# A masked attention kernel on eight cores: VectorE sums five pairs of probability tiles, all denominators share one PSUM bank, the last sums are moved in two parts

## The chip, the cores and the metric

The kernel runs on the 8 cores of one Trainium2 chip, one program on all of them, each with its own 1024 rows. The metric is the device time of the slowest core in microseconds (us), the median over runs. A profile of one execution shows the slowest core; its engines are called PE (TensorE's matmuls), PEld (its weight loads), DVE (VectorE), ACT (ScalarE), POOL (GpSimd) and SP (SyncE).

## The reference

```python
def ref(item_embs, entity_embs, adj, W, a):          # 8192 rows, 8192 entities, 64 features
    Wh = item_embs @ W
    We = entity_embs @ W
    scores = (Wh @ a[:F_out, 0])[:, None] + (We @ a[F_out:, 0])[None, :]
    e = jnp.where(scores > 0, scores, 0.2 * scores)
    e = jnp.where(adj > 0, e, NEG_BIG)
    attention = jax.nn.softmax(e, axis=1)
    return jax.nn.elu(attention @ entity_embs + item_embs)
x = _layernorm(x + ref(x, entity_embs, adj, W, a))
```

So each row needs a numerator of 64 features (its probabilities times the entities) and one denominator (the sum of its probabilities), then an elementwise tail.

## The kernel before

A core's 1024 rows lie along the free axis, in two halves of 512. The entities lie on the partitions, 127 to a tile, 65 tiles in all (numbered 0 to 64). The tiles are cut into five segments of 2, 11, 12, 16 and 24 tiles (`SEGMENTS`), which begin at tiles 0, 2, 13, 25 and 41. Each segment has its own guard, a per-row offset that keeps the exponentials in range, made from the largest code over all of the segment's tiles, so all tiles of a segment must be loaded and coded before its guard.

What is done with a tile, and where:
- POOL's queue loads it (`PIECES`, line 383, cut at the multiples of 5, the segments' ends and `CUTS`); all loads are issued at the start and land one after the other.
- DVE turns it into codes (line 776) and takes the running maximum in pairs (792, 800); the guard follows (812 to 820). Its steps are spread over the tiles of the segment before.
- PE makes the scores in one of three slots of the PSUM tensor `z` (577), and for the first `ROW_TILES[s]` tiles of a segment it also adds the guard by a product with the row `beta_row` (583). For the other tiles SP copies that row into the mask (360).
- `ON_ACT` gives the share of tiles whose exponential is made by ACT alone: a relu into the slot ahead of the scores (412) and the exponential (419). For the others DVE does the first half (834) and ACT the exponential (422).
- PE multiplies the probabilities by the entities into `acc` (`weigh`, 597: per tile two halves of 512 columns, on two column groups), and, a pair of tiles at a time, by a column of ones into `acc_den` (`add_up`, 613: four products, on four column groups, one row each). PE's order is: score two tiles, weigh the two before, add up that pair. A product of 32-bit operands is two instructions in the trace, so `weigh` of two tiles reads x8 and `add_up` of a pair x8.
- In the last segment 7 of 12 pairs (`ADDED_PAIRS`) aren't added up by PE. POOL issues accumulating DMAs (390, 394), one for each of the 14 tiles, into three sums, and at the end PE multiplies those by ones (`add_up_sums`, 623).

At the end of every segment ACT copies `acc` and `acc_den` to SBUF (442, 449), PE turns both with an identity matrix (639, 630) and ACT keeps the turned ones (453, 455). In the last segment DVE joins the four earlier denominators (`join_dens`, 895 to 899), scales and joins the numerators (903, 908, 914), and after the last tile comes the tail: `turn_den`, five small steps on DVE (948 to 954), the numerators (957, 958, 962), then ELU and the norm.

## Time and profile before

| | |
|---|---|
| median of 3 runs | 198.13 us (197.84 to 198.24) |
| the profiled execution | 198.25 us |
| its span, slowest core (core 4) | 196.7 us; the eight cores 194.5 to 196.7 us |
| busy share of the span | PE 76%, DVE 68%, ACT 68%, PEld 21%, POOL 16% |
| chain that ended last | PE 52%, DVE 12%, issue 12%, DMA 12%, ACT 9% |

The span runs from the first to the last instruction of the program on that core. The profiled execution took 198.25 us, 1.55 us more than its span. Shares of busy time are averages over stages with different limits, so what follows is read by stage.

### The profile page before, as it was taken

How to read it: one execution, taken by the hardware profiler on the slowest of the kernel's cores; microseconds unless marked ns; L12 is line 12 of the kernel's file. 1: busy time of each engine (PE TensorE's matmuls, PEld its weight loads, DVE VectorE, ACT ScalarE, POOL GpSimd, SP SyncE). 2: the span in 40 equal slices, each digit the busy share in tenths (PEclk: the TensorE clock that was granted, in tenths of full speed). 3: DMA queues.
4: the chain of work that ended last, by engine and by line, in shares of the span. 5: the costliest groups of instructions: out<-in, count | busy, mean ns of one | idle time of the engine just before them, and what ended most of it. 6: DMA issues, size and time to landing. Idle time of an engine off the chain costs nothing.

```text
span 196.7 us, 2876 instructions; the slowest of 8 cores (194.5 to 196.7 us)
## 1 busy us (share of the span) xinstructions
PE 150.3 (76%) x789; PEld 41.7 (21%) x789; DVE 133.0 (68%) x257; ACT 133.2 (68%) x142; POOL 31.7 (16%) x49
## 2 busy tenths in 40 slices
PE   1404350259999789999999999899999989999700
PEld 0103100111232222232221322232232212322200
DVE  3287669659992799987893968734234598970493
ACT  3003224066979799886999998899799979893210
POOL 7920000000000000000000000000577834500000
PEclk9999999999999999999999999999999999999975
DMA  3999999999999999999999700001559998990001
GB/s 46 204 176 174 172 165 238 227 181 177 170 175 172 177 163 182 172 172 171 176 182 175 133 7 0 0 0 13 212 161 196 197 197 162 198 177 0 3 2 53
DMA packets 5442, 27.33 MB, mean 139 GB/s; under 512 B 856, under 2 KB 946, under 8 KB 4018
## 3 DMA queue, kind: packets, MB, share of 16 engines
q0 software_dynamic: 4464, 24.38, 69.0%
q1 hardware_dynamic: 818, 2.76, 5.4%
q8 instruction: 7, 0.11, 0.2%
q14 instruction: 9, 0.07, 0.2%
q10 hardware_dynamic: 144, 0.00, 0.0%
HBM read 36.49 MB, written 0.26 MB: 187 GB/s over the span
## 4 chain that ended last, share of the span: by engine, by line
PE 52%; DVE 12%; issue 12%; DMA 12%; ACT 9%; POOL 1%; DVEq 1%; ACTq 0%; POOLq 0%
PE acc L597 22%; PE z L577 12%; DMA mask<-adj 12%; PE acc_den L613 10%; ACT z L412 3%; PE z L583 3%; ACT probs L419 2%; DVE largest L792 2%; PE z L549 1%; DVE largest L800 1%; PE z L630 1%; DVE probs L834 1%; ACT probs L422 1%; DVE mask L776 1%; ACT beta_row L435 1%
## 5 line engine op out<-in xcount | busy, mean ns | idle before, releaser
L412 ACT ACTIVATE z<-s_row,t 128x1024 f32<-128x1024 f32 x46 | 51.3, 1114 | 8.9 <-DVE t_max L812 5.8
L597 PE MATMUL acc<-probs,ent_sb 128*64 128x512 f32 x204 | 52.7, 626 | 0.7 <-ACT probs L422 0.7
L419 ACT ACTIVATE probs<-z,t 128x1024 f32<-128x1024 f32 x38 | 41.5, 1106 | 8.3 <-PE z L577 4.3
L577 PE MATMUL z<-mask,score_weights 128*128 128x512 bf16 x130 | 38.6, 396 | 3.3 <-ACT beta_row L435 2.5
L776 DVE TENSOR_SCALAR mask<-mask,w_col 128x1024 bf16<-128x1024 bf16 x65 | 28.5, 481 | 4.8 <-DMA mask<-adj 4.3
L792 DVE TENSOR_TENSOR largest<-largest,mask 128x2048 bf16<-128x2048 bf16 (+1 forms) x24 | 28.7, 1196 | 0.3 <-DVE mask L776 0.2
L834 DVE SCALAR_TENSOR_TENSOR probs<-s_row,t_neg,z 128x1024 f32<-128x1024 f32 x13 | 16.6, 1280 | 16.9 <-PE z L577 15.4
L613 PE MATMUL acc_den<-probs,ones 128*1 128x512 f32 x188 | 25.8, 596 | 0.0
L390 POOL DMA_DIRECT2D mask<-mask x3 | 1.7, 555 | 129.3 <-ACT mask L419 127.6
L422 ACT ACTIVATE probs<-probs,t_col 128x1024 f32<-128x1024 f32 x13 | 14.9, 1143 | 6.1 <-DVE probs L834 6.1
L597 PEld LDWEIGHTS acc<-probs,ent_sb 128*64 128x64 f32 x204 | 12.2, 138 | 25.1 <-issue 24.8
L577 PEld LDWEIGHTS z<-mask,score_weights 128*128 128x128 bf16 x130 | 9.1, 98 | 34.0 <-issue 31.1
L549 PE MATMUL z<-ident_bf,largest 128*128 128x128 bf16 x40 | 3.8, 253 | 13.6 <-DVE largest L800 13.6
L597 PE MATMUL acc<-mask,ent_sb 128*64 128x512 f32 x56 | 13.9, 607 | 0.0
L834 DVE SCALAR_TENSOR_TENSOR mask<-s_row,t_neg,z 128x1024 f32<-128x1024 f32 x6 | 7.7, 1276 | 7.9 <-PE z L583 7.2
L379 POOL TENSOR_TENSOR largest<-largest,ent_sb 128x320 f32<-128x320 f32 x11 | 12.9, 1174 | 0.0
L464 ACT ACTIVATE s_row<-z 128x1024 f32<-128x1024 f32 x1 | 1.0, 1023 | 15.0 <-PE z L533 15.0
L812 DVE TENSOR_REDUCE t_max<-z 128x8 f32<-128x1024 f32 x5 | 6.1, 1225 | 5.1 <-PE z L549 5.1
L383 POOL DMA_DIRECT2D mask<-adj x17 | 9.2, 624 | 0.3 <-issue 0.3
L419 ACT ACTIVATE mask<-z,t 128x1024 f32<-128x1024 f32 x8 | 8.8, 1097 | 0.6 <-PE z L577 0.6
L583 PE MATMUL z<-beta_row,ones_bf 1*128 1x512 bf16 x40 | 8.6, 428 | 0.0
L422 ACT ACTIVATE mask<-mask,t_col 128x1024 f32<-128x1024 f32 x6 | 6.9, 1143 | 1.4 <-DVE mask L834 1.3
(116 smaller groups left out, 121.1 us busy)
## 6 DMA issues: line engine op xcount, KB each, us to landing
mask<-adj POOLq DMA_DIRECT2D x9, 1280.0 KB, 68.8
mask<-mask POOLq DMA_DIRECT2D x10, 512.0 KB, 4.9
mask<-adj POOLq DMA_DIRECT2D x3, 768.0 KB, 27.2
mask<-probs POOLq DMA_DIRECT2D x4, 512.0 KB, 7.5
mask<-adj POOLq DMA_DIRECT2D x3, 512.0 KB, 32.9
ent_sb<-ent SPq DMA_DIRECT2D x1, 1280.0 KB, 14.8
mask<-adj POOLq DMA_DIRECT2D x1, 1024.0 KB, 76.5
ent_sb<-ent SPq DMA_DIRECT2D x1, 800.0 KB, 7.4
```

Source lines behind the costliest of these rows:

```text
L379: nc.gpsimd.tensor_tensor(ent_parts, before, ent_sb[:, k:k + CHUNK, :], ALU.add).then_inc(ent_added, 1)
L383: pool.dma_start(mask[:, at:end, :], adj[c, :, i:i + end - at, :]).then_inc(adj_in[q], 16)
L412: nc.scalar.activation(scores(u % Z_SLOTS), s8_row[:], ACT.Relu, bias=t_8[:, k:k + 1]).then_inc(relu_made, 1)
L419: ins = nc.scalar.activation(probs_of(k), scores(slot), ACT.Exp, bias=t_2[:, k:k + 1])
L422: ins = nc.scalar.activation(probs_of(k), probs_of(k), ACT.Exp, bias=t_col[:, k:k + 1])
L577: mm = pe.matmul(z[:, slot, half], score_weights[:], mask[:, k, half_cols(half)], start=not BY_ACT[k], stop=True, skip_group_check=True)
L583: mm = pe.matmul(z[:, slot, half], ones_bf[at:at + 1, :], beta_row[at:at + 1, s % 2, :], start=False, stop=True, skip_group_check=True)
L597: mm = pe.matmul(acc[half * F:(half + 1) * F, :], ent_sb[:, k, :], probs_of(k)[:, half_cols(half)], start=(k == FIRST[s]), stop=(k == FIRS ...
L613: mm = pe.matmul(acc_den[at:at + 1, :], ones[:, 0:1], probs_of(q)[:, half_cols(half)], start=(PAIR[q] == FIRST_ADDED_UP[s]), stop=True, sk ...
L776: nc.vector.tensor_scalar(mask[:, k, :], mask[:, k, :], 0.0, w_col[:, k:k + 1], ALU.is_gt, ALU.mult).then_inc(code_made, 1)
L792: nc.vector.tensor_tensor(to, before, mask[:, first:last + 1], ALU.max).then_inc(largest_made, 1)
L834: nc.vector.scalar_tensor_tensor(out=probs_of(k), in0=s8_row[:], scalar=t_neg8[:, k:k + 1], in1=scores(Z_OF[k]), op0=ALU.max, op1=ALU.add) ...
```

## The change

- `acc_den` is one bank for the whole kernel. A product with `pick[:, s, :]` (five columns, ones in column s) takes the place of the product with one column of ones, so segment s adds to row s of each column group and the bank isn't emptied between segments. The four `turn_den` and four copies of it (449, 455) in the middle go; the one at the end becomes a product with the 10-column `den_pick`, which also adds the two parities of tiles.
- `SUMMED_PAIRS`: pairs 0, 5 and 6 of segment 3 and pairs 9 and 10 of segment 4 aren't added up by PE. DVE adds their tiles, one `tensor_tensor` of 128x1024 for each tile but the first of a segment (8 in all), three tiles late (`SUM_LAG`), and `add_up_sums` takes five sums in place of three.
- `join_dens` becomes `count_no_edge`, one small step; the rest of it joins the tail, which reads all five rows at once.
- The last copy and turn of `acc` are made in two parts, and the tail's halves are cut to match.
- Tables: `ON_ACT` moves one tile of segment 1 and two of segment 4 from ACT alone to DVE with ACT; `ROW_TILES` gives segment 2 two more tiles with the row product and segment 4 four fewer; the loads get more `CUTS`, and the second part of the entity tables is looked at one tile later (`T_AT`). The ring of probability slots is dealt out by least recent use.

```diff
-ON_ACT = [0.36, 0.97, 0.7, 0.75, 0.52]
+ON_ACT = [0.46, 0.82, 0.7, 0.75, 0.42]
-ROW_TILES = [2, 5, 4, 3, 6]
+ROW_TILES = [2, 5, 6, 3, 2]
-T_AT = [0, 17]
+T_AT = [0, 18]
-CUTS = [18, 25]
-ENT_AFTER_PIECE = [0, 2]
+CUTS = [8, 16, 18, 23, 25, 27]
+ENT_AFTER_PIECE = [0, 3]
+SUMMED_PAIRS = [[], [], [], [0, 5, 6], [9, 10]]
+SUM_LAG = 3
...
             def add_up(k):
...
-                if pair[0] == FIRST[s] and s > 0:
-                    pe.wait_ge(den_evicted, s)
...
-                        mm = pe.matmul(acc_den[at:at + 1, :], ones[:, 0:1], probs_of(q)[:, half_cols(half)],
-                                       start=(PAIR[q] == FIRST_ADDED_UP[s]), stop=True, skip_group_check=True)
+                        mm = pe.matmul(acc_den[at:at + S, :], pick[:, s, :], probs_of(q)[:, half_cols(half)],
+                                       start=(PAIR[q] == 0), stop=True, skip_group_check=True)
...
-            def turn_den(s, slot):
-
-                pe.wait_ge(den_evicted, s + 1)
+            def turn_den(slot):
+
+                pe.wait_ge(den_evicted, 1)
                 for c in range(CB):
-                    mm = pe.matmul(z[:, slot, 1, c * P:(c + 1) * P], den_sb[:, c * P:(c + 1) * P], ident[:],
-                                   start=(c == 0), stop=(c == CB - 1), is_transpose=True)
...
+                    mm = pe.matmul(z[:, slot, 1, c * HALVES * S:(c + 1) * HALVES * S], den_sb[:, c * P:(c + 1) * P],
+                                   den_pick[:].rearrange("p h s -> p (h s)"), start=(c == 0), stop=(c == CB - 1))
+                mm.then_inc(last_den_turned, 1)
...
+            def sum_probs(k):
+
+                if k == FIRST_SUMMED[SEG[k]]:
+                    return
+                dve.wait_ge(probs_made, k + 1)
+                to, before = p_sums[SUM_OF[k]], p_sums[SUM_OF[k]]
+                if PAIR[k] == PAIR[FIRST_SUMMED[SEG[k]]]:
+                    before = probs_of(k - 1)
+                elif SUMS_MADE[k] > 1:
+                    dve.wait_ge(summed, SUMS_MADE[k] - 1)
+                nc.vector.tensor_tensor(to, before, probs_of(k), ALU.add).then_inc(summed, 1)
...
-            def join_dens():
-
+            def count_no_edge():
+
+                nc.vector.tensor_scalar(den_seg[:, S], no_edge[:], float(M), None, ALU.mult)
                 dve.wait_ge(scale_made, 1)
                 dve.wait_ge(sums_kept, S - 1)
...
-                then(nc.vector.tensor_tensor(to, parts[:, :, :, 0:HALVES], parts[:, :, :, HALVES:4], ALU.add))
-                then(nc.vector.tensor_tensor(den_seg[:, 0:S - 1], den_seg[:, 0:S - 1], scale[:, 0:S - 1], ALU.mult))
-                then(nc.vector.tensor_reduce(den[:], den_seg[:, 0:S - 1].rearrange("p s b -> p b s"), AX_X, ALU.add))
```

How this moves the instructions is seen at three places. The first is PE in the last tiles of segment 3 and the first of segment 4, from the turn of segment 4's `largest` on; before, it stands so:

```order
L549 MATMUL z<-ident_bf,largest 128x128 x8
L577 MATMUL z<-mask,score_weights 128x512 x4
L597 MATMUL acc<-probs,ent_sb 64x512 x4
L613 MATMUL acc_den<-probs,ones 1x512 x4
L557 MATMUL z<-ident_bf,beta 32x128 x8
L577 MATMUL z<-mask,score_weights 128x512 x4
L597 MATMUL acc<-probs,ent_sb 64x512 x4
L613 MATMUL acc_den<-probs,ones 1x512 x4
```

And after:

```order
L582 MATMUL z<-ident_bf,largest 128x128 x8
L610 MATMUL z<-mask,score_weights 128x512 x4
L630 MATMUL acc<-probs,ent_sb 64x512 x4
L590 MATMUL z<-ident_bf,beta 32x128 x8
L610 MATMUL z<-mask,score_weights 128x512 x4
L630 MATMUL acc<-probs,ent_sb 64x512 x4
```

Both pairs (5 and 6 of segment 3) have lost their four products with the ones. At the same place on DVE, between the guard's last step and segment 4's first tiles, there stands after:

```order
L862 TENSOR_SCALAR beta<-guard_b 128x8
L890 TENSOR_TENSOR mask<-mask,probs 128x1024 x2
L876 SCALAR_TENSOR_TENSOR probs<-s_row,t_neg,z 128x1024
L890 TENSOR_TENSOR mask<-mask,probs 128x1024 x2
L876 SCALAR_TENSOR_TENSOR mask<-s_row,t_neg,z 128x1024
```

Before there was only the third of these rows between the guard and the small steps of `join_guards`; the four sums stand around it now, and tile 42 has come to DVE. The last place is the end of PE's work, from the score of tile 64 on, before:

```order
L577 MATMUL z<-mask,score_weights 128x512 x2
L597 MATMUL acc<-mask,ent_sb 64x512 x2
L613 MATMUL acc_den<-mask,ones 1x512 x4
L623 MATMUL acc_den<-mask,ones 1x512 x6
L613 MATMUL acc_den<-probs,ones 1x512 x4
L597 MATMUL acc<-probs,ent_sb 64x512 x2
L630 MATMUL z<-ident,den_sb 128x128 x4
```

And after:

```order
L610 MATMUL z<-mask,score_weights 128x512 x2
L630 MATMUL acc<-mask,ent_sb 64x512 x2
L657 MATMUL acc_den<-mask,pick 5x512 x10
L644 MATMUL acc_den<-mask,pick 5x512 x4
L630 MATMUL acc<-mask,ent_sb 64x512 x2
L664 MATMUL z<-den_pick,den_sb 128x10 x4
```

The add-up of pair 10 is gone here (that of pair 9 a few rows earlier), ten products with the sums stand where six were, and the turn has 10 columns where it had 128.

## Rows read from the trace of the kernel before

**Rows 1.** Busy us by stretch: PE, PEld, DVE, ACT, POOL; clock, DMA share, GB/s

```profile
45.00:63.50 18.50, 18.50 (x93) 4.52 (x91) 14.41 (x20) 15.13 (x17) 0.00 (x0) 1.00 1.02 174
63.50:88.80 25.30, 22.72 (x134) 6.47 (x131) 21.58 (x42) 22.30 (x25) 0.00 (x0) 1.00 1.02 173
88.80:126.40 37.60, 36.61 (x204) 8.95 (x205) 29.85 (x45) 34.16 (x36) 0.00 (x0) 1.00 0.63 109
126.40:139.20 12.80, 12.80 (x80) 3.55 (x80) 4.60 (x13) 11.58 (x12) 1.22 (x2) 1.00 0.06 9
139.20:179.80 40.60, 39.57 (x190) 10.46 (x190) 24.72 (x31) 35.98 (x38) 20.61 (x25) 1.00 0.85 180
```

**Rows 2.** Chain that ended last: start, length in us, engine, tile, line

```profile
110.85 0.58 PE z L630 x4
...
118.09 0.97 PE z L577 x4
119.06 1.87 PE acc L597 x8
120.93 0.97 PE acc_den L613 x8
...
135.28 0.32 PE z L583 x2
...
183.33 0.60 PE z L630 x4
```

**Rows 3.** Timeline of ACT (start, length, line; idle before and its releaser)

```profile
150.13 1.11 ACT L412 ACTIVATE z<-s_row,t 128x1024 f32<-128x1024 f32 x1
...
153.21 1.11 ACT L412 ACTIVATE z<-s_row,t 128x1024 f32<-128x1024 f32 x1
...
159.66 1.15 ACT L422 ACTIVATE probs<-probs,t_col 128x1024 f32<-128x1024 f32 x1 [1.12 <-DVE probs L834]
```

**Rows 4.** Timeline of DVE at the start

```profile
22.65 1.28 DVE L776 TENSOR_SCALAR mask<-mask,w_col 128x1024 bf16<-128x1024 bf16 x3
26.26 0.88 DVE L776 TENSOR_SCALAR mask<-mask,w_col 128x1024 bf16<-128x1024 bf16 x2 [2.34 <-DMA mask<-adj]
...
31.32 0.87 DVE L776 TENSOR_SCALAR mask<-mask,w_col 128x1024 bf16<-128x1024 bf16 x2
```

**Rows 5.** Issues of the loads on POOL's queue, from the timeline

```profile
2.02 9.17 POOL L383 DMA_DIRECT2D mask<-adj  x17 [0.25 <-issue]
```

**Rows 6.** The load of tiles 10 to 12: issues by size, us to landing

```profile
mask<-adj POOLq DMA_DIRECT2D x1, 768.0 KB, 27.2
```

**Rows 7.** Timeline of DVE in segments 3 and 4

```profile
106.65 1.28 DVE L834 SCALAR_TENSOR_TENSOR probs<-s_row,t_neg,z 128x1024 f32<-128x1024 f32 x1 [3.25 <-PE z L577]
...
155.96 1.50 DVE L896 TENSOR_TENSOR den_seg<-den_seg,scale 128x32 f32<-128x32 f32 x1
...
165.49 3.38 DVE L908 TENSOR_TENSOR mask<-mask 128x512 f32<-128x512 f32 x2
...
169.99 0.68 DVE L908 TENSOR_TENSOR mask<-mask 128x512 f32<-128x512 f32 x1
```

**Rows 8.** Groups by line and shape: DVE's product of the sums' shape

```profile
L720 DVE TENSOR_TENSOR largest<-ent_sb,wa 128x1024 f32<-128x1024 f32 x3 | 3.7, 1222 | 3.3 <-DMA ent_sb<-ent 3.2
```

**Rows 9.** Busy time by stretch while the accumulating DMAs run (columns as in the first group)

```profile
144.00:146.00 2.00, 2.00 (x14) 1.02 (x10) 1.15 (x1) 1.77 (x2) 2.00 (x3) 1.00 0.65 262
...
164.00:166.00 2.00, 2.00 (x12) 0.49 (x16) 1.71 (x2) 2.00 (x3) 1.51 (x2) 1.00 0.57 109
...
174.00:176.00 2.00, 2.00 (x10) 0.51 (x8) 1.60 (x3) 2.00 (x3) 0.00 (x0) 1.00 1.10 211
176.00:178.00 2.00, 2.00 (x14) 0.42 (x14) 0.00 (x1) 1.86 (x2) 0.00 (x0) 1.00 0.22 41
```

**Rows 10.** Timeline of POOL and its last accumulating DMA's issue

```profile
144.77 0.93 POOL L394 DMA_DIRECT2D mask<-mask  x1
...
169.58 0.86 POOL L394 DMA_DIRECT2D mask<-mask  x1 [0.43 <-issue]
```

More of the change, by code:

```diff
@@ L207, in build_program @@
         p_sums = [mask[:, at:at + 2].bitcast(F32).rearrange("p t n -> p (t n)")
-                  for at in range(SUM_BASE, SUM_BASE + 2 * ACCUMULATORS, 2)]
+                  for at in range(SUM_BASE, LATE_BASE, 2)]
         h, e_h, y, res = (spare(q) for q in range(4))
@@ L255, in build_program @@
         probs_used = sem("probs_used")
-        den_added = [sem(f"den_added{q}") for q in range(ACCUMULATORS)]
+        den_added = [sem(f"den_added{q}") for q in range(ADDING_SUMS)]
+        summed = sem("summed")
         den_evicted = sem("den_evicted")
@@ L279, in stretch, with in_part, blocks_of @@
             return columns.rearrange("p (b o) -> p b o", o=1).broadcast_to([P, RB, width])
-        def in_part(part):
-            return slice(part * CB, (part + 1) * CB)
+        def in_part(rows, part):
+            by_half = rows.rearrange("p (h c) f -> p h c f", h=HALVES)
+            return by_half[:, :, part * CB // 2:(part + 1) * CB // 2]
+        def blocks_of(part):
+            return [h * CB + c for h in range(HALVES) for c in range(part * CB // 2, (part + 1) * CB // 2)]
         def half_cols(half):
@@ L336, in wait_probs_free @@
                 for q in [q for q in ADDED if PAIR[q] == before]:
-                    n = ADDED.index(q)
-                    engine.wait_ge(den_added[n % ACCUMULATORS], 16 * (n // ACCUMULATORS + 1))
+                    engine.wait_ge(den_added[SUM_OF[q]], 16 * (TURN[q] + 1))
+                last_summed = [q for q in SUMMED if PAIR[q] == before][-1:]
+                for q in last_summed:
+                    engine.wait_ge(summed, SUMS_MADE[q])
         @block.sync
@@ L441, in evict_acc, with evict_den @@
                     act.wait_ge(sums_turned, s)
-                nc.scalar.activation(acc_sb[:], acc[:], ACT.Copy).then_inc(acc_evicted, 1)
-            def evict_den(s):
-                act.wait_ge(probs_used, PAIR[FIRST[s + 1] - 1] + 1)
-                if s > 0:
-                    act.wait_ge(sums_turned, s)
+                parts = 1 if s + 1 < S else 2
+                for part in range(parts):
+                    columns = slice(part * BANK // parts, (part + 1) * BANK // parts)
+                    nc.scalar.activation(acc_sb[:, columns], acc[:, columns], ACT.Copy).then_inc(acc_evicted, 1)
+            def evict_den():
+                act.wait_ge(probs_used, PAIR[KT - 1] + 1)
                 nc.scalar.activation(den_sb[:], acc_den[:], ACT.Copy).then_inc(den_evicted, 1)
@@ L649, in weigh_until @@
                 for k in range(weighed_tiles, end):
-                    if ENDS_PAIR[k] and k not in ADDED:
+                    if ENDS_PAIR[k] and k not in ADDED + SUMMED:
                         add_up(k)
@@ L916, in join_no_edge @@
                 ins.then_inc(num_made, 1)
-            joins = [(join_dens, ())] + [(scale_num, (s,)) for s in range(S - 1)] + [(join_num, (s,)) for s in range(1, S - 1)]
+            joins = [(count_no_edge, ())] + [(scale_num, (s,)) for s in range(S - 1)] + [(join_num, (s,)) for s in range(1, S - 1)]
             joins += [(join_no_edge, (first,)) for first in range(0, RB, CB)]
@@ L941, in _ @@
                     step(*where)
+            for k in range(KT - SUM_LAG, KT):
+                if k in SUMMED:
+                    sum_probs(k)
             for step, where in joins:
@@ L958, in _ @@
             then(nc.vector.tensor_tensor(num, num, x_sb[:], ALU.add))
-            dve.wait_ge(sums_turned, S)
-            for b in range(RB):
-                at = b % CB * P + b // CB * F
-                ins = nc.vector.scalar_tensor_tensor(out=h[:, b, :], in0=z[:, last, 0, at:at + F], scalar=scale[:, S - 1, b:b + 1],
-                                                     in1=num[:, b, :], op0=ALU.mult, op1=ALU.add)
-                if b % CB == CB - 1:
-                    ins.then_inc(h_made, 1)
+            for part in range(2):
+                dve.wait_ge(sums_turned, S + part)
+                for b in blocks_of(part):
+                    at = b % CB * P + b // CB * F
+                    ins = nc.vector.scalar_tensor_tensor(out=h[:, b, :], in0=z[:, (last + part) % Z_SLOTS, 0, at:at + F],
+                                                         scalar=scale[:, S - 1, b:b + 1], in1=num[:, b, :],
+                                                         op0=ALU.mult, op1=ALU.add)
+                ins.then_inc(h_made, 1)
             var, rstd = (stat[:, q, :] for q in range(2))
@@ L979, in _ @@
                 dve.wait_ge(tail_step, tail_steps + part + 1)
-                for b in range(part * CB, (part + 1) * CB):
+                for b in blocks_of(part):
                     ins = nc.vector.bn_stats(out=half_stats[:, b, :], in_=y[:, b, :])
```

147 lines of the change are left out of this document (87 added, 60 removed).

## Prediction

> **What bounds the kernel now.** I read the busy time by stretch first. From 45 us to the end of the matmuls TensorE is busy nearly all the time: 18.50 of 18.50 us in segment 1, 36.61 of 37.60 in segment 3, 12.80 of 12.80 and 39.57 of 40.60 in segment 4 [rows 1]. Only the stretch from 63.5 to 88.8 is slack (22.72 of 25.30), where DVE codes the tiles of segment 3 and is busy 21.58 us. So from 88.8 us on, work taken from PE is worth its length until another engine is met, and the next is close: ACT is busy 34.16 of 37.60 us in segment 3 and 35.98 of 40.60 in segment 4 [rows 1]. The chain of work then gives PE's unit prices, since its pieces stand back to back: scores of two tiles 0.97 us, weighing them 1.87, adding up their pair 0.97, the row product 0.32, the turn of the denominators 0.58 [rows 2]. A pair costs PE 3.81 us with its add-up and 2.84 without. ACT's price for a pair of which one tile comes by way of DVE is the distance of two relus, 153.21 - 150.13 = 3.08 us [rows 3]. With an add-up PE is the slower, without one ACT is. That is the point on which the size hangs: the change takes add-ups from PE and must not run into ACT.
>
> **The change part by part**, up to the last score, as seen by PE.
>
> *Start.* DVE waits 2.34 us at 26.26 for the load of tiles 5 to 9 [rows 4]. Loads land one after the other, so with a cut at 8 tiles 5 to 7 are there some two tiles' time sooner, and DVE can go on as soon as tile 4 is done (22.65 + 1.28 = 23.9 us). The gain would be 2.2 us, but two steps later it needs tile 10, coded from about 31.7 us now (the second of the pair at 31.32, [rows 4]). Its load is the fourth of 17 that take 9.17 us to issue, so it is issued at about 2.02 + 3 x 0.59 = 3.8 us [rows 5] and lands 27.2 us later [rows 6], at 31.0. So DVE can gain 0.65 us there, not 2.2. I take -0.65, with 0 and -2.2 as ends.
>
> *Denominators in one bank.* Four turns in the middle go, one each in segments 1 to 4: -0.58 each [rows 2]. ACT loses four copies of 128x512 and four small ones; it gains nothing that I count, but it needs that room below. The products with five columns in place of one go to the same four column groups; I cost them at nothing. The bound above, if the groups no longer ran side by side, is the last rival. The wait of each segment's first add-up on the emptied bank goes too; nothing waited there. The ring's new order frees tile 47 from the add-up of segment 3's last pair, which is long done by then.
>
> *Pairs summed by DVE.* In segment 3 pair 0 is taken out between 88.8 and 126.4 (-0.97), pairs 5 and 6 between 126.4 and 139.2 (-1.94); in segment 4 pairs 9 and 10 (-1.94). The order of the two programs shows no other product moved with them.
>
> *Row products.* Segment 2 gets two more (+0.64), segment 4 four fewer (-1.28) at 0.32 [rows 2]. Segment 4's tile 43 now relies on the copied row, which SP can issue only once the guard's row is made. Before, tile 47 was the first; both the guard and tile 43 move forward with PE, so I count no wait, and if the copy is late PE stops at tile 43.
>
> *DVE's side.* The trace has no sum of two 128x1024 probability tiles. The nearest is the product of the same shape and type, 1.22 us [rows 8]; the scaling of 128x512 without company took 0.68, twice that is 1.36 [rows 7]. I take 1.22: 8 sums are 9.8 us, three more first halves (1.28 each, [rows 7]) 3.8 us. In segment 3 one sum stands behind tile 28's first half, before which DVE idled 3.25 us [rows 7], so there is cover. The four around the guard of segment 4 fall where DVE was busy 4.60 of 12.80 us [rows 1]: 4.9 us of sums and 1.28 for tile 42 leave about 2 us. Queued behind them is tile 42's first half, for which ACT's exponential waits; that is the tightest place. `join_dens` goes, and with it a step that took 1.50 us [rows 7], behind which tile 53's first half came late and let ACT idle 1.12 us at 159.66 [rows 3]; for PE I take 0.7 us of that back.
>
> *How far ACT allows it.* In 88.8 to 126.4 PE loses 0.97 + 0.58 = 1.55 us and had 0.99 us idle; ACT was idle 37.60 - 34.16 = 3.4 us and loses a copy. I take -1.5. Between 139.2 and 179.8 PE loses 1.94 + 1.28 + 0.58 = 3.8 us; ACT, idle 4.6 us, loses a relu of 1.1. It has room if its waits shrink with PE's. I take -3.8 - 0.7 = -4.5, with -1.9 (ACT keeps 3.9 us of its waits) and -5.6 as ends.
>
> *The end.* Ten products with the sums in place of six are one more round of the four column groups than now, at most a pair's 0.97, on the shared groups about +0.87. The last of DVE's sums (tile 62) is behind tile 63's first half and two other sums: started 1.0 us after the score of tiles 62 and 63 begins, 1.28 + 3 x 1.3 later, so 6.2 us. PE arrives there at 0.97 + 1.87 + 0.54 + 1.01 = 4.4 us and has eight other products of 1.9 us first: 6.3 us. It just fits; 0.1 us of cover. The last turn is 0.60 now [rows 2]. With 10 columns it streams a twelfth, but an ordinary 32-bit product takes two instructions where the turn took one. Between 0.3 and 1.1 us; I take 0.6. By the Trainium skill, "TensorE: Matmul & The Clock Gate", section "LDWEIGHTS (loading the stationary operand)", a load takes its columns divided by 1.2 GHz, so 8 loads of 128 columns would be an estimated 0.85 us, and the sum 0.25 us worse. DVE's tail has one small step fewer, about -0.2 with the wider first step counted, and the two-part move of `acc` shortens nothing, because `acc` isn't what DVE waits for there: -0.1 for all of it.
>
> **The sum.** To 63.5 us: -0.65 - 0.58 = -1.2. To 88.8: +0.64 - 0.58 = +0.1. To 126.4: -1.5. To 139.2: -1.94. To 179.8: -4.5. Then +0.87 and -0.1. Together -8.3 us against the profiled execution's 198.25, so 189.95; that execution lies 0.1 us above the median of 198.13, so I forecast 189.8 us.
>
> **The rivals.**
>
> *ACT sets the pace.* Where pairs have no add-up, 3.08 us stand against 2.84 [rows 2, 3], and after the change more pairs have none. If ACT keeps its waits, 2.6 us less come from segment 4 and 0.9 less from segment 3: 189.8 + 3.5 = 193.3. For it: the pace of 3.08 us. Against it: two relus fewer in segment 4, and tiles 53 and 54 both by way of DVE.
>
> *The accumulating DMAs set the end.* They keep the DMA engines full: seven between their start behind the issue at 144.77 [rows 10] and 165.1, at share 1.0 until the share falls to 0.57 in 164 to 166 [rows 9], 19.6 us, so 2.8 us each; four more until about 176.4. PE comes for the sums at 179.8, 3.4 us later. PE will come 9 us earlier; tile 44's probabilities, with which the run of eleven starts, come 4.5 us (PE's lead at tile 43) and four row products (1.3) earlier, so the run starts at about 139.7 in place of 145.5. Then 7 x 2.8 = 19.6 and 4 x 2.7 = 10.8 end at 170.1, against PE at 170.8. Cover 0.7 us. If the run starts 2 us later, PE waits 1.3 us: 191.1; if each add also takes 0.1 more, 192.2.
>
> *DVE's sums are late.* The join of 128x512 took 1.69 us (3.38 for two) while POOL worked and 0.68 when it didn't [rows 7]: POOL's last issue is at 169.58 [rows 10]. If the last three sums fell into such company they would take 3 x 3.4 us and end 6.5 us later: 196.3. If only their issue gaps are larger, 0.5 to 1.5 us: 191. Against it: POOL's last add is issued some 8 us before these sums. This rests on the rows; the rule, in "GPSIMD Engine Reference", section "8. Key points" of the Trainium skill, says that GpSimd contends with DVE instructions with two SBUF inputs, and by that rule, the trace agrees.
>
> *More than I count.* The start gains 2.2 us and PE's waits vanish: 189.8 - 1.5 - 1.1 = 187.2.
>
> *Slower.* The five-column product no longer runs four to a time but two, as the 64-column one does (1.87 for four, [rows 2]). Then each of 21 add-ups and 2.5 rounds of sums costs 0.9 more: +21 us, 211 us. It decides from 0.97 + 8.3 / 23.5 = 1.32 us a pair. For it: no row has five rows out. Against it: the group is picked by where the product starts, and five columns fit where one did.
>
> **How the numbers follow.** Forecast 0.48 (188.5 to 191.2), ACT's pace 0.18, DMAs 0.14, late sums 0.08, more than I count 0.07, slower 0.03; 0.02 is left for no change, by any mishap that eats 8 us. The range reaches from the larger gain's end to past ACT's, 186.8 to 193.8, and leaves the long-sum and slower cases out. A measurement here tells 0.2% from no change: faster 0.95, same 0.01, slower 0.04.
>
> **What the next profile would show.** The five-wide add-up at 0.97 us a pair; the guard of segment 4 turned at about 123.8 us instead of 126.4 (-2.6), tile 43 scored at about 134.7; PE at the products with the sums at 170.8, without a wait there on DVE or a DMA; ACT busy over 0.9 from 120 us on; two-tile sums of 1.22 us. The forecast is wrong if PE shows waits on ACT between 135 and 165 us of more than 2 us in all, if an add-up costs over 1.1 us, or if the last sum or the last DMA ends after PE is there.

## The result and the profile after

The changed kernel takes 193.18 us (median of 4 runs, 192.23 to 193.57) against 198.19 us (median of 4, 197.84 to 198.42) for the kernel before on the same chip. The ratio is 0.9742, 95% interval 0.9703 to 0.978: faster, by 5.0 us where 8.3 were forecast. The range of 186.8 to 193.8 holds it.

Busy us of the five engines from guard 3 on, on the slowest core (5, span 192.0), between the same events as the last three of [rows 1]; columns PE, PEld, DVE, ACT, POOL, clock, DMA share, GB/s:

```profile
88.90:125.60 36.70, 35.43 (x192) 8.39 (x193) 30.90 (x46) 33.57 (x34) 0.00 (x0) 1.00 0.65 113
125.60:137.30 11.70, 11.25 (x65) 3.27 (x66) 9.93 (x16) 10.86 (x12) 0.50 (x1) 1.00 0.05 6
137.30:173.40 36.10, 35.53 (x160) 9.50 (x158) 27.12 (x33) 33.27 (x34) 21.43 (x26) 1.00 0.96 204
```

PE was busy 12.80 of 12.80 us in the second of these stretches and is now busy 11.25 of 11.70; DVE went from 4.60 to 9.93 there, as the four sums and one more first half make it. The last stretch ran 40.60 us and runs 36.10.

The chain of work that ended last, ahead of guard 4 (start, length, engine, tile, line):

```profile
116.42 1.13 ACT z L448
117.54 0.14 issue
117.68 0.59 PE z L610 x2
118.27 1.87 PE acc L630 x8
120.14 0.97 PE acc_den L644 x8
```

Against [rows 2], the five-wide add-up of a pair (L644) still takes 0.97 us, and weighing two tiles (L630) 1.87. New is that the chain goes over to ACT and comes back to PE with a gap of 0.14 us.

DVE's timeline: the first two of its sums around guard 4, and its sums at the end of segment 4:

```profile
128.61 2.56 DVE L890 TENSOR_TENSOR mask<-mask,probs 128x1024 f32<-128x1024 f32 x2
...
171.25 3.88 DVE L890 TENSOR_TENSOR mask<-mask 128x1024 f32<-128x1024 f32 x3
```

A sum costs 1.28 to 1.29 us in these runs (2.56 / 2, 3.88 / 3), near the 1.22 taken from [rows 8]. The end of PE's work, from the products with the sums to the turn:

```profile
173.31 3.10 PE L657 MATMUL acc_den<-mask,pick 128*5 128x512 f32 x20
176.11 1.16 PE L644 MATMUL acc_den<-mask,pick 128*5 128x512 f32 x8
177.20 1.08 PE L630 MATMUL acc<-mask,ent_sb 128*64 128x512 f32 x4
178.21 0.97 PEld L664 LDWEIGHTS z<-den_pick,den_sb 128*128 128x128 f32 x8 [0.81 <-issue]
178.21 1.06 PE L664 MATMUL z<-den_pick,den_sb 128*128 128x10 f32 x8
```

Twenty passes with the sums stand where twelve did, and the turn is eight passes with eight weight loads of 0.12 us where it was four passes in 0.60 us [rows 2].

Spans of single cores differ by up to 2 us with the landing of the first loads, so stages are compared by the median over the eight cores of each stage's length, read from the timelines:

| stage | before | after | change | forecast |
|---|---|---|---|---|
| start to guard 2's turn | 63.73 | 63.15 | -0.6 | -1.2 |
| to guard 3's turn | 23.86 | 24.17 | +0.3 | +0.1 |
| to guard 4's turn | 37.62 | 36.70 | -0.9 | -1.5 |
| to the score of tile 43 | 12.83 | 11.64 | -1.2 | -1.9 |
| to the products with sums | 40.29 | 36.05 | -4.2 | -4.5 |
| to the turn of the denominators | 3.68 | 4.79 | +1.1 | +0.9 |
| to the end | 13.29 | 13.76 | +0.5 | -0.1 |

The changes add up to -5.0, the forecast to -8.2 with its rounding. The large term, segment 4, came within 0.3; the others fell short by 0.2 to 0.7 each.

The row to guard 3's turn needs a caution. In the seven other runs with the new cuts, all their loads and six row tiles in segment 2 its median was 24.6 to 25.1, with DVE's waits for loads there; 24.17 on seven cores was not met again with these loads.

### The profile page after: what moved, and what is told of

It is laid out like the page before. It is cut to its first block, busy times and chain, and to the rows that moved or that the text cites. A ratio compares the mean times of both kernels' runs of the same rounds, so it can differ in the third digit from the quotient of the medians.

```text
span 192.0 us, 2789 instructions; the slowest of 8 cores (189.8 to 192.0 us)
## 1 busy us (share of the span) xinstructions
PE 144.8 (75%) x741; PEld 40.2 (21%) x741; DVE 145.0 (76%) x267; ACT 127.8 (67%) x132; POOL 33.9 (18%) x53
## 4 chain that ended last, share of the span: by engine, by line
PE 32%; DMA 20%; DVE 18%; issue 13%; ACT 10%; POOL 2%; another core or an unknown queue 2%; DVEq 1%; ACTq 0%; POOLq 0%
DMA mask<-adj 20%; PE acc L630 15%; PE z L610 8%; PE acc_den L644 4%; ACT probs L455 4%; DVE largest L834 4%; ACT z L448 4%; DVE mask L818 3%; POOL mask L411 2%; DVE t_raw L766 2%; DVE largest L762 2%; PE acc_den L657 2%; DVE probs L876 1%; ACT mask L455 1%
## 5 line engine op out<-in xcount | busy, mean ns | idle before, releaser
L448 ACT ACTIVATE z<-s_row,t 128x1024 f32<-128x1024 f32 x43 | 47.8, 1113 | 9.2 <-DVE t_max L854 6.9
L630 PE MATMUL acc<-probs,ent_sb 128*64 128x512 f32 x196 | 49.9, 619 | 0.4 <-ACT probs L458 0.4
L455 ACT ACTIVATE probs<-z,t 128x1024 f32<-128x1024 f32 x35 | 38.3, 1104 | 8.5 <-PE z L616 5.3
L876 DVE SCALAR_TENSOR_TENSOR probs<-s_row,t_neg,z 128x1024 f32<-128x1024 f32 x14 | 17.9, 1278 | 8.2 <-PE z L610 8.1
L644 PE MATMUL acc_den<-probs,pick 128*5 128x512 f32 x156 | 20.7, 593 | 0.0
L458 ACT ACTIVATE probs<-probs,t_col 128x1024 f32<-128x1024 f32 x14 | 16.0, 1141 | 6.9 <-DVE probs L876 6.8
L630 PEld LDWEIGHTS acc<-probs,ent_sb 128*64 128x64 f32 x196 | 11.8, 139 | 23.6 <-issue 23.3
L630 PE MATMUL acc<-mask,ent_sb 128*64 128x512 f32 x64 | 16.2, 609 | 0.2 <-ACT mask L455 0.2
L876 DVE SCALAR_TENSOR_TENSOR mask<-s_row,t_neg,z 128x1024 f32<-128x1024 f32 x8 | 10.1, 1277 | 4.3 <-PE z L610 4.3
L411 POOL DMA_DIRECT2D mask<-adj x21 | 11.3, 622 | 0.2 <-issue 0.2
L458 ACT ACTIVATE mask<-mask,t_col 128x1024 f32<-128x1024 f32 x8 | 9.2, 1147 | 1.4 <-DVE mask L876 1.3
```

The lines of the kernel that those rows point to most:

```text
L411: pool.dma_start(mask[:, at:end, :], adj[c, :, i:i + end - at, :]).then_inc(adj_in[q], 16)
L448: nc.scalar.activation(scores(u % Z_SLOTS), s8_row[:], ACT.Relu, bias=t_8[:, k:k + 1]).then_inc(relu_made, 1)
L455: ins = nc.scalar.activation(probs_of(k), scores(slot), ACT.Exp, bias=t_2[:, k:k + 1])
L458: ins = nc.scalar.activation(probs_of(k), probs_of(k), ACT.Exp, bias=t_col[:, k:k + 1])
L630: mm = pe.matmul(acc[half * F:(half + 1) * F, :], ent_sb[:, k, :], probs_of(k)[:, half_cols(half)], start=(k == FIRST[s]), stop=(k == FIRS ...
L644: mm = pe.matmul(acc_den[at:at + S, :], pick[:, s, :], probs_of(q)[:, half_cols(half)], start=(PAIR[q] == 0), stop=True, skip_group_check= ...
```

## The experiments

My first theory was that the missing 3 us lie in ScalarE: with fewer add-ups it is the pace of segment 3. The rivals were that PE stays the pace and each part is worth less than I priced it, that the loads pin guard 3, and that DVE's sums or the DMAs end the products with sums late. Ratios are to the kernel before, run beside each; times of different experiments are compared by them. Stage lengths are medians over the cores of one execution each.

**One part alone.** The bank, its one turn, the two-part move of `acc` and the ring's new order, with the five tables of before and no sums:

```
-ON_ACT = [0.46, 0.82, 0.7, 0.75, 0.42]
+ON_ACT = [0.36, 0.97, 0.7, 0.75, 0.52]
-ROW_TILES = [2, 5, 6, 3, 2]
+ROW_TILES = [2, 5, 4, 3, 6]
-T_AT = [0, 18]
+T_AT = [0, 17]
-CUTS = [8, 16, 18, 23, 25, 27]
-ENT_AFTER_PIECE = [0, 3]
+CUTS = [18, 25]
+ENT_AFTER_PIECE = [0, 2]
-SUMMED_PAIRS = [[], [], [], [0, 5, 6], [9, 10]]
+SUMMED_PAIRS = [[], [], [], [], []]
```

> Only the one bank for the denominators with its one turn, and the last sums in two parts: no pair summed by VectorE, shares of the tiles, rows and cuts as in the kernel before. Theory 1 (each of the four turns and evictions that are gone is worth 0.58, the stall of joining the denominators 0.7, the longer turn at the end costs 0.5): 198.2 - 2.3 - 0.7 + 0.5 = 195.7. Theory 2 (the turns were hidden behind waits for ScalarE's tiles or for the row steps): 197.5 to 198.2.

Measured: 196.92 us, ratio 0.9927 (0.991 to 0.9944), so 1.45 us won: between the two theories. Stage by stage, against before: 27.55 to 27.21 for guard 1 to guard 2, 23.86 to 23.54 to guard 3, 37.62 to 37.20 to guard 4, 12.83 to 12.84, then 40.29 to 39.40. Each of the three turns that can be seen alone was worth 0.3 to 0.4 us, not 0.58, and the last one together with the stall of `join_dens` 0.9, not 1.28. The turn at the end and what follows it took 0.5 us more (13.29 to 13.82).

**No sums.** The last line of that diff alone.

> No pair is summed by VectorE; the five pairs go back to PE's add-ups, everything else of the change stays. Theory 1 (PE sets the pace only in segment 4; in segment 3 ScalarE was already the pace, so the three pairs of segment 3 were worth about 2.1 us and not 2.91; the two of segment 4 their full 1.94): products with sums at the end fall from 3.9 to about 2.6 us, so 193.2 + 2.1 + 1.9 - 1.3 = 195.9. Theory 2 (PE is the pace throughout, as in the prediction): 193.2 + 4.85 - 1.3 = 196.7 or more. Theory 3 (VectorE's sums cost elsewhere what they save): within 0.4 us of 193.2.

Measured: 195.21 us, ratio 0.985 (0.9831 to 0.9869). So shares, rows and cuts are worth 0.0077 x 198.2 = 1.5 us (1.3 forecast), and the five sums 0.0108 x 198.2 = 2.1 us, where the forecast had 4.85 - 0.87 = 4.0. The stages say the same within the uncertainty of some 0.9: 37.20 to 36.70, 12.84 to 11.64, 38.11 to 36.05, and 3.68 to 4.79 at the end, in all -2.65.

**Only segment 4's pairs summed.**

```
-SUMMED_PAIRS = [[], [], [], [0, 5, 6], [9, 10]]
+SUMMED_PAIRS = [[], [], [], [], [9, 10]]
```

> Only pairs 0, 5 and 6 of segment 3 go back to PE; the two pairs of segment 4 are still summed by VectorE. Theory 1 (ScalarE was already the pace in segment 3): about 2.1 us lost there, about 0.6 us won at the end (one set of products less): 194.7. If ScalarE's pace is the whole of it, as little as 193.6. Theory 2 (PE is the pace): 193.2 + 2.9 - 0.6 = 195.5. In the profile theory 1 has ScalarE with the same distance from guard 4's turn to the score of tile 43 within 0.5 us.

Measured: 195.78 us, ratio 0.987 (0.9848 to 0.9892). By these ratios the three pairs of segment 3 are worth 2.5 us, but the uncertainty is some 0.9, which tells no theory from the other. The two of segment 4 alone gain nothing measurable (0.985 and 0.987, the intervals overlap). The trace says more. From guard 3's turn to the score of tile 43, on core 3 of each, busy time first of the changed kernel:

```profile
87.05:135.39 48.34, 46.63 (x257) 11.61 (x257) 40.99 (x62) 44.37 (x45) 0.46 (x1) 1.00 0.52 88
```

With the three pairs on PE:

```profile
88.09:138.14 50.05, 49.07 (x281) 12.17 (x281) 35.62 (x54) 44.63 (x45) 1.42 (x2) 1.00 0.52 91
```

PE's waits on ACT (us in total, times, longest), in the same order:

```profile
PE z L610 <- ACT z L448: 0.5, 2, 0.3
PE z L610 <- ACT probs L455: 0.4, 1, 0.4
```

```profile
PE z L610 <- ACT z L448: 0.2, 1, 0.2
```

Twenty-four passes are gone, 3 x 0.97 = 2.9 us at the chain's price, and the stage is 1.71 us shorter. PE's waits on ACT rise from 0.2 to 0.9 us. The two new ones stand right behind the places of the missing add-ups. This is PE behind pair 0's, core 3 of the changed kernel:

```profile
114.91 0.60 PE L610 MATMUL z<-mask,score_weights 128*128 128x512 bf16 x2
115.81 0.59 PE L610 MATMUL z<-mask,score_weights 128*128 128x512 bf16 x2 [0.30 <-ACT z L448]
116.33 1.94 PE L630 MATMUL acc<-probs,ent_sb 128*64 128x512 f32 x8
```

From the first score to the weighing are 1.42 us, where two scores back to back take 0.97. So a listed wait of 0.30 costs 0.45, since the passes on its two sides no longer overlap; with the pairs on PE there is no wait here. Up to this place pair 0 had brought its full 0.97. The wait of 0.44 ahead of tile 42's score costs 0.58 in the same way. The two take 1.03 of 2.9 us back; the other 0.2 of the 1.2 missing lies in small steps around the guard's turn. PE is still busy 96% of the stage. ACT is busy 92% of it, and its idle time fell from 50.05 - 44.63 = 5.4 us to 4.0: it had slack and has less. With segment 4's pairs alone, the stage up to the products with sums falls from 38.11 to 36.56 us and the products grow from 3.68 to 4.74, so 0.5 us is left of 1.94, within what the times can tell. The expectation of theory 1, that guard 4 to tile 43 would stay within 0.5 us, missed: it took 12.84 with the pairs on PE and 11.64 without.

**Fewer tiles on ScalarE.** If ScalarE were the pace, one pass less would help:

```
-ON_ACT = [0.46, 0.82, 0.7, 0.75, 0.42]
+ON_ACT = [0.46, 0.82, 0.7, 0.6875, 0.42]
```

> In segment 3, 11 of 16 tiles instead of 12 get their score argument from ScalarE and 5 instead of 4 from VectorE; nothing else differs from the changed kernel. Theory 1 (ScalarE is the pace of segment 3 once the pairs are summed by VectorE): one pass of 1.1 us less on ScalarE is 0.5 to 1.1 us off the stages from guard 3's turn to the score of tile 43 (36.70 and 11.64 now), so about 192.4. Theory 2 (PE is the pace there): no change. Theory 3 (VectorE with its guard work, the sums and one more pass of 1.27 is late): up to 1.3 us slower.

Measured: 199.13 us, ratio 1.0032 (1.0013 to 1.0051): 5.7 us slower than the changed kernel, more than any theory had. Guard 3 to guard 4 falls to 36.18, as theory 1 has it. But the table also puts tile 37 on DVE, behind guard 4's chain of small steps. Core 3:

```profile
128.82 1.15 ACT L458 ACTIVATE probs<-probs,t_col 128x1024 f32<-128x1024 f32 x1 [4.00 <-DVE probs L876]
131.12 2.04 PE L610 MATMUL z<-mask,score_weights 128*128 128x512 bf16 x4 [3.13 <-ACT z L448]
133.09 3.68 PE L630 MATMUL acc<-probs,ent_sb 128*64 128x512 f32 x8
```

ACT, which works in order, waits 4.00 us for tile 37, and PE 3.13 us for ACT. Then the scores of two tiles take 2.04 and the weighing 3.68, twice their length in the chain above. The granted clock says why: 0.50 on core 3 over those 5.59 us, and on core 4, which had the same wait of 3.13 us, 1.00:

```profile
131.12:136.71 5.59, 5.57 (x13) 1.02 (x13) 3.32 (x4) 5.45 (x6) 0.00 (x0) 0.50 0.10 8
```

```profile
122.94:137.77 14.83, 11.26 (x64) 3.24 (x65) 11.29 (x17) 10.69 (x12) 0.45 (x1) 1.00 0.06 5
```

Core 4 takes 14.83 us from guard 4 to tile 43, core 3 17.05: the late tile costs 3.2 us by its wait and 2.2 by the clock.

**The fifth tile elsewhere.** Tile 30 in place of tile 37, so that only the number of passes counts:

```
     BY_ACT = [a for s in range(S) for a in on_act(s)]
+    BY_ACT[30] = False
```

> Tile 30's score argument is made by VectorE instead of ScalarE, all other tiles stay where they are (28, 32, 36 and 40 by VectorE). The fifth tile is far ahead of guard 4's chain, so the wait of 4.0 us for tile 37 of the run with fewer tiles on ScalarE should not come. Theory 1 (ScalarE is the pace of segment 3): the distance from guard 3's turn to guard 4's falls from 36.70 to about 36.2 or less and the next stage stays 11.64: 192.7. Theory 2 (PE is the pace, or VectorE's lateness moves guard 4): the distance stays 36.7 or grows, 193.2 to 194.

Measured: 193.87 us, ratio 0.9764 (0.9746 to 0.9782), so 0.4 us slower than the changed kernel at the middle, with overlapping intervals. The stage to guard 4 grew from 36.70 to 37.79, the next stayed at 11.64. Core 0:

```profile
107.89 1.22 DVE L891 TENSOR_TENSOR mask<-probs 128x1024 f32<-128x1024 f32 x1
109.02 1.22 DVE L835 TENSOR_TENSOR largest<-largest,mask 128x2048 bf16<-128x2048 bf16 x1
110.16 0.48 DVE L819 TENSOR_SCALAR mask<-mask,w_col 128x1024 bf16<-128x1024 bf16 x1
110.56 1.27 DVE L877 SCALAR_TENSOR_TENSOR probs<-s_row,t_neg,z 128x1024 f32<-128x1024 f32 x1
```

```profile
111.92 1.15 ACT L459 ACTIVATE probs<-probs,t_col 128x1024 f32<-128x1024 f32 x1 [1.90 <-DVE probs L877]
```

Tile 30's first half stands behind the sum of pair 0 (L891) and two steps towards the guard; ACT lost the 1.1 us of a pass and waited 1.90. Taking a pass from ScalarE doesn't help where DVE gives it back late. That is no clean test of theory 1, since ACT's shorter work and DVE's lateness come together; the 36.18 of the run before, which spoke for it, is taken up under "The end".

**An add-up more on PE, at the same place.** The direct test of PE's price there: segment 3's sum leaves the end and comes after tile 42. Three other edits are in this run, the old cuts with their `T_AT` and `ENT_AFTER_PIECE` among them:

```
                         weigh_until(scored - LAG)
+                        if early_sums and scored >= FIRST[S - 1] + 2:
+                            add_up_sums(early_sums)
+                            early_sums = []
...
-ADDED_PAIRS = [[], [], [], [], [0, 1, 2, 3, 4, 7, 8]]
+ADDED_PAIRS = [[], [], [], [], [0, 1, 2, 3, 4, 6, 7]]
-ROW_TILES = [2, 5, 6, 3, 2]
+ROW_TILES = [2, 5, 4, 3, 2]
...
-CUTS = [8, 16, 18, 23, 25, 27]
+CUTS = [18, 25]
```

> Four edits whose places can be told apart in the profile. Segment 3's sum of VectorE is added up by PE after tile 42 instead of at the end: theory 1 (ScalarE is the pace there) has the stage to the score of tile 43 within 0.1 of 11.64 and the products with sums 0.4 us shorter at the end; theory 2 (PE is the pace) has the 0.4 us again there. PE adds up pair 8 and the accumulating DMAs take pair 6 instead, so the last DMA is issued earlier: the wait of 0.2 to 0.5 us among the products with sums goes if the DMA is its cause. The cuts of the loads and the 4 row tiles of segment 2 are as in the kernel before: guard 3's turn stays near 87.6 if the loads pin it, and comes 0.6 earlier if PE's row passes do. Together 192.3 by theory 1, 193.0 by theory 2.

Measured: 194.01 us, ratio 0.9776 (0.9759 to 0.9794). The products with segment 3's sum take 1.03 us ahead of tile 43, because alone they fill two of the four column groups:

```profile
134.59 1.03 PE L657 MATMUL acc_den<-mask,pick 128*5 128x512 f32 x4
```

The stage grows from 11.64 to 12.50, 0.86 of it: theory 2, PE sets the pace there, behind its last wait for ACT. The end gained nothing. The last score to the turn took 6.56 us before the edit (1.77 + 4.79) and 6.57 after it, now with a listed wait on DVE's last sum:

```profile
171.37 1.89 PE L657 MATMUL acc_den<-mask,pick 128*5 128x512 f32 x12
173.56 0.60 PE L657 MATMUL acc_den<-mask,pick 128*5 128x512 f32 x2 [0.30 <-DVE mask L894]
```

Guard 2 to guard 3 took 23.43, against 24.17 with the old cuts and six row tiles (the run `e3_old_cuts` below): the two row tiles are worth 0.7 us there, near the forecast's 0.64.

**Rows and loads.** Segment 2's rows alone, the old cuts alone (`CUTS`, `T_AT` and `ENT_AFTER_PIECE` of the first diff), and five mask tiles not loaded at all. In the last, DVE makes the codes of tiles 30 to 34 from the masks of tiles 25 to 29, so the output is that of other data; the instructions are the same:

```
-ROW_TILES = [2, 5, 6, 3, 2]
+ROW_TILES = [2, 5, 4, 3, 2]
```

> Segment 2 has 4 row tiles as in the kernel before, instead of 6. Theory 1 (PE is the pace there, each row pass is 0.32): the distance from guard 2's turn to guard 3's falls from 24.17 to 23.5 and the kernel takes 192.6. Theory 2 (the row passes are hidden, or tile 17 then waits for its beta to land): no change, with PE idle at that tile.

> The mask and entity loads are cut as in the kernel before, the rest is of the changed kernel. Theory 1 (the new cuts win about 0.65 us at the start and lose 0.3 to 1.3 us again where the piece with tile 35 lands late): between 192.6 and 193.8, with the first guard's turn at about 37.0 instead of 36.3 and VectorE's wait ahead of tile 35 under 1.2 us. Theory 2 (the new cuts only win): 193.8. Theory 3 (the late load is the main reason why the gain was 5 and not 8 us): under 192.6.

```
                 c, i = at // CHUNK, at % CHUNK
+                if at == 30:
+                    continue
```

> The mask tiles 30 to 34 are not loaded; their codes are made from tiles 25 to 29 instead, so the output is of other data, with the same instructions on every engine and 5 of 65 tiles less to load (about 7.5 us of the queue). Theory 1 (VectorE's wait of 0.9 to 3.2 us for the mask of tile 35 pins guard 3's turn near 87.6 us in every kernel run so far, and takes what was won ahead of it): the wait is gone, guard 3 turns at 86.5 or earlier, 192.2 for the kernel. Theory 2 (PE and VectorE have as much work there, and the wait is only slack): guard 3 stays within 0.2 of 87.3 and the kernel at 193.2.

Measured: rows 193.55 us (0.9771, 0.9747 to 0.9794), cuts 193.30 (0.9757, 0.9733 to 0.9781), loads 193.14 (0.9735, 0.9717 to 0.9752). None differs measurably from the changed kernel. With fewer rows and the new cuts the stage is 24.28 long; with the old cuts and the many rows 24.17; with old cuts and few rows 23.43. So two limits lie on each other: PE's rows at 24.17 and, with the new cuts, the load of tile 35. In the changed kernel seven cores have 24.17 and core 5, the slowest, 25.43, where DVE waited 3.2 us for that load; without the five loads all eight have 24.17 and core 0 shows no wait for a load. The wait, core 5 of the changed kernel:

```profile
DVE mask L818 <- DMA mask<-adj: 3.2, 1, 3.2
```

Theory 1 of that run, the loads as a pin for guard 3, falls for the median core of these two executions. It holds in the others: with the new cuts, six row tiles and all loads seven runs have 24.6 to 25.1 in the median, so 0.5 to 1.0 us over 24.17. The cuts do what was forecast at the start (guard 1 turns at 35.62 against 36.33, with the old cuts at 36.64), and a later load takes most of it back.

**The end.** The order of the sums, the kind of turn, and at last an earlier DVE sum with DVE's last tile moved away from guard 4:

```
-                for q, s in enumerate(SUM_SEG):
+                for q, s in sorted(enumerate(SUM_SEG), key=lambda x: x[1]):
```

> At the end PE adds up segment 3's sum of VectorE first (it is ready since about 140), then the three sums of the accumulating DMAs and last segment 4's sum. Theory 1 (PE waits about 0.5 us for the second accumulating DMA to land): the products with sums start at the same time and the turn of the denominators comes 0.3 to 0.5 us earlier, 192.8. Theory 2 (the gap is only PE's own, or VectorE's last sum is what ends it): no change from 193.2.

Measured: 193.80 us (0.9766, 0.9747 to 0.9785); sums to turn 5.00 instead of 4.79. The order is no clean test: DVE's last sum stays the last, and now it follows a sum on its own two column groups. But the second accumulated sum, the late one, still sets the time: on the two cores where its DMA landed 0.2 and 0.6 us after PE's first product the stage took 4.79, on the six where it landed 1.0 to 1.1 after, 4.91 to 5.07.

```
-                    mm = pe.matmul(z[:, slot, 1, c * HALVES * S:(c + 1) * HALVES * S], den_sb[:, c * P:(c + 1) * P],
-                                   den_pick[:].rearrange("p h s -> p (h s)"), start=(c == 0), stop=(c == CB - 1))
+                    mm = pe.matmul(z[:, slot, 1, c * P:(c + 1) * P], den_sb[:, c * P:(c + 1) * P], ident[:],
+                                   start=(c == 0), stop=(c == CB - 1), is_transpose=True)
```

> The one turn of the denominators is by four transposes of 128 columns instead of the eight passes of the float32 product with ones; VectorE then multiplies two parts of 40 columns and reduces 88 instead of 48. Theory 1 (the product is dearer because each of its four blocks loads its weights twice, 8 loads of 0.12): turn 1.17 to 0.76, VectorE 0.2 to 0.3 longer after it: 193.0. Theory 2 (the length of the turn is hidden, since the last weigh product and the eviction of acc end last): within 0.1 of 193.2 with the turn shorter.

Measured: 193.80 us (0.9776, 0.9738 to 0.9814). From the turn's start to DVE's first step on it the time falls from 1.17 to 0.76 us, and the rest grows from 12.59 to 12.96: what the turn gains, DVE's wider steps and a wait for the turned `acc` behind them take. The turn, core 4:

```profile
176.55 0.65 PE L664 MATMUL z<-ident,den_sb 128*128 128x128 f32 x4
```

```
+    for k, by_act in ((31, False), (32, True), (34, False), (36, True)):
+        BY_ACT[k] = by_act
...
-                if k - SUM_LAG in SUMMED:
-                    sum_probs(k - SUM_LAG)
+                lag = SUM_LAG if s < S - 1 else 2
+                if k - lag in SUMMED:
+                    sum_probs(k - lag)
```

> Two edits at places that can be told apart. In segment 3 VectorE makes the score arguments of tiles 28, 31, 34 and 40 instead of 28, 32, 36 and 40, so ScalarE's and VectorE's counts are those of the changed kernel and only the last pass of VectorE ahead of guard 4 moves. If what counts is what stands in VectorE's row just ahead of the guard (as the run with five tiles on VectorE has it, with 36.18 there), the distance from guard 3's turn to guard 4's falls from 36.70 to about 36.2 and the next stage stays 11.64; if that gain came from ScalarE's one pass less, it stays 36.7. In segment 4 VectorE's sums follow the tiles by two and not by three: if VectorE's last sum ends the products with sums late, the distance from them to the turn of the denominators falls from 4.79 to 4.65 or less (PE's own 28 passes), if PE's passes or the accumulating DMAs set it, it stays. Both: 192.5; neither: 193.2; slower than 193.5 if a sum that comes earlier holds up a score argument behind it.

Measured: 194.14 us (0.9779, 0.9765 to 0.9793). Guard 4 did come after 36.19 us instead of 36.70, and the next stage took 12.15 instead of 11.64: together 48.34 in both kernels. An earlier guard is no gain where PE's work up to tile 43 stays the same. ACT's passes are as many as in the changed kernel, so the 36.18 of the run with fewer tiles on ScalarE came from where DVE's tiles lie, and not from ACT's pass. With that theory 1 has lost its one support.

The last 0.7 us of this run's time are not its edits: guard 3 turned at 88.09 instead of 87.32, with DVE's wait for loads.

The sums to the turn took 4.93 in the median, although DVE's last sum ended 1.14 us after PE's first product there instead of 1.82. The cores tell why. Where the last accumulating DMA landed 1.0 us after that product (six cores), the stage took 4.91 to 4.95; core 4, at 0.7, took 4.67, and core 1, at 0.3, took 4.54:

```profile
173.18 2.32 PE L659 MATMUL acc_den<-mask,pick 128*5 128x512 f32 x18
...
177.72 1.06 PE L666 MATMUL z<-den_pick,den_sb 128*128 128x10 f32 x8
```

So PE's 28 passes and the weighing need 4.54 us. Core 5 of the changed kernel shows the wait in its chain, with the last DMA's issue and its time to landing:

```profile
173.38 0.96 PE acc_den L657 x4
174.34 0.06 issue
174.40 2.01 PE acc_den L657 x16
```

```profile
166.09 0.86 POOL L421 DMA_DIRECT2D mask<-mask  x1 [1.54 <-DMA mask<-probs]
```

```profile
mask<-mask POOLq DMA_DIRECT2D x1, 512.0 KB, 8.2
```

Four passes start at 173.31, the others wait until 174.40, and the DMA lands at 166.09 + 8.2 = 174.3. The list of waits has nothing of it, because four passes are still running. In the changed kernel this DMA landed 0.1 to 1.0 us after PE's first product on all eight cores; in the kernel before it landed 2.2 to 2.3 us ahead of it. DVE's last sum ended 1.82 us after that product, and on the five cores with 4.79 the turn starts 2.97 us after the sum's end, as it also does with segment 4's pairs alone and in the run with the early add-up. On the three others, at 4.90 to 4.97, the DMA is the later one. No run is measurably faster than the changed kernel.

## Why the forecast was too large

**Right, with sizes.** The five-wide add-up costs 0.97, as forecast, and the 211 us rival is out. `join_dens` and its stall are gone. Segment 4, the largest term, gave 4.2 of 4.5 us: four row tiles 1.28 of 1.28 (39.40 to 38.11 between the bank alone and no sums; two tiles also move to DVE there, so the rows' part is not seen alone), two pairs 2.06 against 1.94 (38.11 to 36.05, segment 3's sums present too), turn and stall 0.9 of 1.28. Segment 2's rows cost 0.64 (23.54 to 24.17). DVE's sums are 1.22 to 1.29 us long. ACT is busy 0.93 and 0.92 of the last two stretches, as forecast, and PE's waits on ACT between 135 and 171 us are 0.5 us on core 3, under the 2 us named.

**What was luck.** The measured 193.2 us lies 0.6 inside the range's upper end. The rival "ACT sets the pace" named 193.3, but by 2.6 us less from segment 4, which came nearly in full; the sum is met by other misses.

The times on the slowest core were to be 123.8 for guard 4's turn, 134.7 for tile 43 and 170.8 for the sums; they are 125.6, 137.3 and 173.3.

**Wrong: "four turns in the middle go, -0.58 each".** The price was the length of the piece in the chain, which counts it to its end. PE starts the next product before that. Core 1 in segment 3, before and with the bank alone:

```profile
109.24 0.66 PE L630 MATMUL z<-ident,den_sb 128*128 128x128 f32 x4
109.74 0.60 PE L639 MATMUL z<-ident,acc_sb 128*128 128x128 f32 x4
110.17 0.59 PE L577 MATMUL z<-mask,score_weights 128*128 128x512 bf16 x2
```

```profile
109.70 0.66 PE L678 MATMUL z<-ident,acc_sb 128*128 128x128 f32 x4
110.20 0.59 PE L610 MATMUL z<-mask,score_weights 128*128 128x512 bf16 x2
```

The next score starts 0.93 us after the first turn, and 0.50 us after the one that is left, so PE saves 0.43. The stage to guard 4 became 0.42 shorter (37.62 to 37.20): it kept all of it, and no other engine took anything back. In the two stages ahead 0.34 and 0.32 were kept (27.55 to 27.21, 23.86 to 23.54). With the stall's 0.7, which came to about 0.5, the bank alone gives 1.45 us where its terms in the forecast (4 x 0.58, 0.7, 0.1) make 3.1. That is half of the miss, and 0.6 of it is the end, told below.

**Wrong: pairs 0, 5 and 6 at 0.97 each.** To guard 4 I took the pair and the turn as -1.5, to tile 43 the two pairs as -1.94. They gave 0.9 (0.4 the turn, 0.5 the pair) and 1.2. PE saved the add-ups in full and then waited for ACT, at the two places shown above. The rival "ACT sets the pace" named this and priced it at 0.9 for segment 3.

The step that failed is the comparison of ACT with PE. The 3.08 us for a pair are of segment 4, where every second tile comes by way of DVE; in segment 3 it is one of four. ACT there, core 4 before:

```profile
100.06 1.12 ACT L412 ACTIVATE z<-s_row,t 128x1024 f32<-128x1024 f32 x1
101.11 1.09 ACT L419 ACTIVATE probs<-z,t 128x1024 f32<-128x1024 f32 x1
102.30 1.12 ACT L412 ACTIVATE z<-s_row,t 128x1024 f32<-128x1024 f32 x1
```

A tile by ACT alone takes it 2.24 us. Three of them and some 1.1 us for the fourth tile's exponential are an estimated 7.8 us for two pairs, against 2 x 3.81 = 7.6 of PE with both add-ups. So "with an add-up PE is the slower" did not hold in segment 3: the two were level before, and an add-up less lets PE run into ACT at once. ACT's idle 3.4 us lie elsewhere in the stage. That ACT is not the pace of the whole stage is shown by the round put on PE (11.64 to 12.50); it is close enough to return part of a gain.

**Wrong: the end at +0.87 and -0.1.** It was +1.1 and +0.5. The passes were right: 4.54 - 3.68 = 0.86 where nothing was late. The other 0.25 is waiting, for DVE's last sum on five cores and for the last DMA on three. The forecast gave the sum 0.1 us of cover and the DMA 0.7; both came after PE could use them, which is one of the signs of a wrong forecast that it names. The turn was priced at 0.6, from the bounds 0.3 to 1.1, and takes 1.06, with its loads 0.97. By the rule in "TensorE: Matmul & The Clock Gate", section "LDWEIGHTS (loading the stationary operand)", of the Trainium skill, the columns divided by 1.2 GHz, the eight loads are an estimated 0.85; the trace has 0.97 for them. It didn't pay to mend the turn alone: the transposes' run has it at 0.65 and the same total.

**Half wrong: the start.** Guard 1's turn is 0.7 us earlier in the median, as forecast (0.65). It is not seen later: the kernel with the old cuts takes the same time. The forecast counted no wait for the later loads. On the slowest core the load of tile 35 took 1.3 us back, and in the other runs with the new cuts 0.5 to 1.0 in the median.

**The other rivals.** The accumulating DMAs and DVE's sums were both late, as told. They cost a quarter of a microsecond together, less than the 0.5 us and more that the rivals named. PE itself was at the sums at 171.7 us in the median, 0.9 later than forecast. DVE's last sums took 1.29 us each with POOL done. A join of 128x512 in POOL's company, the first of these rows, took 1.20, and without it 0.69:

```profile
163.08 1.20 DVE L954 TENSOR_TENSOR mask<-mask 128x512 f32<-128x512 f32 x1
...
165.48 0.69 DVE L954 TENSOR_TENSOR mask<-mask 128x512 f32<-128x512 f32 x1
```

"GPSIMD Engine Reference", section "8. Key points", of the Trainium skill says that GpSimd contends with DVE instructions that have two SBUF inputs, and the trace agrees.

## What to carry to other kernels

Price a removed piece by the step on its engine, from its start to the start of the next piece, and not by its length to its end: the turn was 0.58 us long in the chain and 0.43 as a step. Then compare the next engine with it over the tiles at that very place, not over the stage: ACT's share of 0.91 left 3.4 us idle, but pair 0 kept 0.5 of 0.97 us and the two pairs at the guard 1.2 of 1.94. A test of one part alone settles this better than the sum: here the bank gave half of its terms. A list of waits without an entry doesn't show that nothing was late; compare when an operand landed with when it was used. And where an engine works in order, ask of each tile moved to it what stands ahead of it at that place: one tile behind a guard's chain cost more than the whole change won.
